# VectorE's order at the loop's start and in the norm changed, V's bias folded through Wo, and V's copy moved to ScalarE

## The chip, the cores and the metric

One Trainium2 chip (trn2), one core. The metric is device microseconds of one execution; the kernel before has a median of 1428.5 us over three runs (1427.0 to 1428.92).

## The reference

Eight batches of 1024 tokens by 256 are treated alike:

```
xn = layernorm(x)
# _L0_attn_ref(xn): 16 heads, window W = 64, band |i - j| <= W
q, k, v = xn @ Wq + bq, xn @ Wk + bk, xn @ Wv + bv
attn = softmax(where(mask, einsum('bnqhd,bnkhd->bhnqk', q, kc) * scale, -1e9))
a = einsum('bhnqk,bnkhd->bnqhd', attn, vc).reshape(b, s, d) @ Wo + bo
h = layer_norm(a + xn, g1, b1)
attn_out = layer_norm(gelu(h @ W1 + c1) @ W2 + c2 + h, g2, b2)
# _L0_ffn_ref(xn): the expert with the largest gate value
chosen = argmax(xn @ gate_w.T)
ffn_out = xn + expert_w[chosen] @ xn
out = x + attn_out + ffn_out
```

## The kernel before

The five engines run programs written out by hand, each with its own order, held together by semaphores. A batch is one **turn**, and each turn also prepares the next batch. P is 128, T = 8 is the number of token tiles of a batch, and a turn goes through these stages:

- **The loop**, 32 steps `k` (`STEPS`). In a step TensorE makes two transposed scores (`scores_t`, L1233), ScalarE takes their exponentials (L1026), GpSimd masks the band (`band`, L489 and L494; in steps 22 to 27 VectorE does the second half), and two steps later TensorE multiplies with V (`values`, L1320). In between stands work for the next batch: in steps 1 to 13 the rest of the second form of the scores (`scores`, L1226 and L1241), of which VectorE takes the row maxima (`maxima`, L753); `max_cols` (L758), which copies transposed maxima; the norm of x, that is `rstd` on GpSimd (L424), xn tiles on VectorE (L655, two in each step from `XN_AT`), transposes on TensorE (from `XT_AT`), xn_high on ScalarE (L985) and xn_low on VectorE (L662); and the products for Q and K in thirds, from step `QK_AT` = 12.
- **The stage behind the loop** (`b_stage`). For each of the tiles of the next batch TensorE makes V and the gate values in one product (L1131 to L1134), ScalarE copies the gate values (`gate_out`, L1000) and VectorE writes V with its bias (`v_out`, L679). For the present batch VectorE normalizes the attention output (L771, L775), TensorE transposes it and multiplies by Wo (L1351, L1359), VectorE adds the residual (`b_sum`, L780) and collects the norm's statistics; two halves get their rstd on GpSimd (L434) and a shift (`n1_shift`, L797).
- **The norm and W1** (`d_stage`). The normalized tiles are transposed (L1140), split by ScalarE into a high part (`n1_high`, L990) and by VectorE into a low one (`n1_low`, L668), and 16 W1 units follow on TensorE (L1131, L1132, L1134), each with a gelu on ScalarE (L1082, L1040) and `gelu_low` on VectorE (L849). A unit from the fourth on waits for the gelu_low three units ahead of it. Between them stands the routing of the next batch: `one_hot` (L686 to L699), ranks (L1186, L1189), `routing_tiles` (L707 to L716), `routing_positions` (L721 to L728), `routing_experts` (L732 to L737), and `send`, eight indirect scatters of rows that GpSimd issues (L527). Scores of the next batch come at the units in `W1_STEPS`.
- **W2 and the sorted tiles** (`d_stage`, second part). Eight W2 tiles (L1396, L1397, L1400) beside the expert products of the next batch (sorted by `send`; transposes L1201). VectorE sums and takes statistics of each output tile (`f_stats`: L826, L626, L832, L834), GpSimd computes its rstd (L427), VectorE finishes it (`f_out`: L838, L843). At the end come `keep_positions` (L740) and `c1_stage` (L639 and L641: mean and variance of all tiles of the batch after the next).

GpSimd's order around the loop's start is the one to follow: eight rstd of one column each (L427), then the rstd of eight columns for the next batch (L424), then the masks of step 0.

```
XN_AT = 2
XT_AT = XN_AT + 4
QK_AT = T + 4
RES_AT = XN_AT + 6
```

## Time and profile before

| | |
|---|---|
| median of three runs | 1428.5 us (1427.0 to 1428.92) |
| the profiled execution | 1426.5 us, span 1424.8 us |
| mean granted clock of TensorE | 0.952 |
| TensorE busy | 1181.1 us (83%) |
| VectorE busy | 896.6 us (63%) |
| ScalarE busy | 731.0 us (51%) |
| GpSimd busy | 680.5 us (48%) |

The span is the time from the first to the last instruction of the profiled execution. Busy shares are means over stages that differ much, so the rows below are read by stage. A line number is that of the kernel before; a number in brackets behind a row of a timeline is the idle time of that engine just ahead of it, with what ended it. The turns are alike; turn 1, the second batch, goes from 310.8 to 472.2 us.

### The profile page before, as it was taken

To read this page: it belongs to the slowest core of one execution; us is meant where nothing else is said; L and a number is where in the kernel's file an instruction comes from. 1 tells how busy PE (TensorE), PEld (TensorE's weight loads), DVE (VectorE), ACT (ScalarE), POOL (GpSimd) and SP (SyncE) were. 2 spreads that over 40 slices of the span, in tenths; PEclk is the share of its full clock that TensorE was granted. 3 is DMA by queue.
4 is the path that set the end of the run, shared out by engine and by line. 5 is a ranking of instruction groups with operands and counts; after the bars stand their busy time and mean duration, and the time that the engine had idled before them with its cause. 6 is when DMAs were issued, how large, how long until landed. Compare 5 with 4: busy or idle time off the path is not lost.

```text
span 1424.8 us, 32139 instructions
## 1 busy us (share of the span) xinstructions
PE 1181.1 (83%) x11720; PEld 712.4 (50%) x11720; DVE 896.6 (63%) x2159; ACT 731.0 (51%) x1434; POOL 680.5 (48%) x864
## 2 busy tenths in 40 slices
PE   0626888889979898898979899798988898798887
PEld 0314435564637446474546545374455645365356
DVE  8664727675568735676467745687376754676355
ACT  1312664537563574536654375535845375545762
POOL 6320665427650464506752366505754267414861
PEclk9958999999999998999999999999999999999989
DMA  8594377235933377234953359334772349413010
GB/s 258 138 214 137 98 160 152 76 113 123 205 112 105 119 155 141 71 120 121 192 137 96 117 126 161 111 105 132 160 157 73 115 109 204 127 50 102 6 26 31
DMA packets 126231, 176.44 MB, mean 124 GB/s; under 512 B 11104, under 2 KB 95968, under 8 KB 122976
## 3 DMA queue, kind: packets, MB, share of 16 engines
q1 hardware_dynamic: 103168, 132.43, 33.6%
q0 software_dynamic: 22912, 41.95, 16.5%
q8 instruction: 100, 1.64, 0.5%
q14 instruction: 51, 0.42, 0.1%
HBM read 82.85 MB, written 85.07 MB: 118 GB/s over the span
## 4 chain that ended last, share of the span: by engine, by line
PE 59%; DVE 13%; issue 11%; POOL 6%; ACT 4%; DMA 3%; another core or an unknown queue 2%; SPq 0%; DVEq 0%; POOLq 0%; ACTq 0%
PE bank L1320 8%; PE bank L1233 8%; PE bank L1131 6%; PE bank L1132 5%; PE bank L1134 5%; PE bank L1226 4%; PE bank L1400 3%; DVE m_sb L753 3%; PE bank L1396 3%; PE bank L1397 3%; PE bank L1201 2%; DMA ys_dram<-xn 2%; PE bank L1359 2%; PE bank L1165 2%
## 5 line engine op out<-in xcount | busy, mean ns | idle before, releaser
L1026 ACT ACTIVATE pool<-bank 128x512 f32<-128x512 f32 x512 | 289.2, 599 | 141.8 <-PE bank L1233 139.9
L753 DVE TENSOR_REDUCE m_sb<-bank 128x2 f32<-128x384 f32 x512 | 261.4, 552 | 88.4 <-PE bank L1241 81.7
L489 POOL TENSOR_SCALAR_AFFINE_SELECT pool<-pool 128x512 f32<-128x512 f32 x256 | 191.3, 747 | 137.9 <-ACT pool L1026 137.9
L1233 PE MATMUL bank<-q_s,k_s 128*128 128x256 f16 x1024 | 189.2, 283 | 10.5 <-ACT pool L1026 4.5
L427 POOL TENSOR_TENSOR rs<-ve,neghalf 128x1 f32<-128x1 f32 x64 | 36.8, 575 | 335.8 <-DVE ve L834 335.8
L1320 PE MATMUL bank<-pool,v_a 128*32 128x256 f32 (+2 forms) x2560 | 165.4, 349 | 23.5 <-POOL pool L494 15.8
L1226 PE MATMUL bank<-k_s,q_s 48*64 48x192 f16 x2048 | 96.7, 264 | 82.1 <-DVE m_sb L753 69.2
L1233 PEld LDWEIGHTS bank<-q_s,k_s 128*128 128x128 f16 x1024 | 79.4, 99 | 141.4 <-issue 103.2
L1012 ACT ACTIVATE xn<-bank 128x256 f32<-128x256 f32 x120 | 46.1, 384 | 192.1 <-PE bank L1134 181.4
L494 POOL TENSOR_SCALAR_AFFINE_SELECT pool<-pool 128x512 f32<-128x512 f32 x208 | 141.1, 678 | 0.0
L849 DVE TENSOR_TENSOR pool<-bank,pool 128x512 f16<-128x512 f32 x128 | 88.3, 690 | 82.4 <-ACT pool L1040 56.9
L1082 ACT ACTIVATE bank<-bank,c1c 128x512 f32<-128x512 f32 x128 | 84.7, 662 | 93.8 <-PE bank L1134 60.7
L1131 PE MATMUL bank<-tr_h,w_h 128*128 128x512 f16 x256 | 101.0, 394 | 32.1 <-DVE tr_l L668 18.5
L1226 PEld LDWEIGHTS bank<-k_s,q_s 48*64 48x64 f16 x2048 | 40.9, 107 | 154.6 <-issue 154.5
L1396 PE MATMUL bank<-w_h,pool 128*128 128x256 f16 x512 | 115.6, 273 | 0.0
L1397 PE MATMUL bank<-w_l,pool 128*128 128x256 f16 x512 | 115.6, 272 | 0.0
L674 DVE SCALAR_TENSOR_TENSOR pool<-bank,bqk,pool 128x512 f16<-128x512 f32 x64 | 48.0, 749 | 104.6 <-ACT pool L995 104.6
L540 POOL DMA_INDIRECT res_r<-ys_dram,pos_y x64 | 99.7, 1558 | 18.4 <-issue 18.4
L1132 PE MATMUL bank<-tr_l,w_h 128*128 128x512 f16 x256 | 100.6, 393 | 0.0
L1320 PEld LDWEIGHTS bank<-pool,v_a 128*32 128x32 f32 x2560 | 54.9, 111 | 87.7 <-issue 45.6
L527 POOL DMA_INDIRECT xs_dram<-xn,pos x64 | 63.2, 988 | 50.5 <-DVE pos L728 33.1
L1134 PE MATMUL bank<-tr_h,w_l 128*128 128x512 f16 x256 | 79.4, 393 | 0.0
(160 smaller groups left out, 2413.7 us busy)
## 6 DMA issues: line engine op xcount, KB each, us to landing
pair_dram<-pool SPq DMA_DIRECT2D x96, 256.0 KB
xn<-xs_dram SPq DMA_DIRECT2D x40, 384.0 KB, 3.8
ys_dram<-xn SPq DMA_DIRECT2D x120, 128.0 KB, 1.8
q_s<-pair_dram SPq DMA_DIRECT2D x32, 384.0 KB, 6.1
k_s<-pair_dram SPq DMA_DIRECT2D x32, 384.0 KB, 8.1
x_sb<-in_L_attn_x SPq DMA_DIRECT2D x8, 1024.0 KB, 6.1
res_dram<-in_L_attn_x SPq DMA_DIRECT2D x8, 1024.0 KB, 7.3
res_dram<-xn POOLq DMA_DIRECT2D x8, 1024.0 KB, 8.0
```

What stands on the lines that cost most here:

```text
L489: nc.gpsimd.affine_select(out=p, in_=p, compare_op=ALU.is_ge, fill=0.0, base=0, pattern=[[0, 4], [1, 2 * W]], channel_multiplier=-1).then_ ...
L494: nc.gpsimd.affine_select(out=p, in_=p, compare_op=ALU.is_ge, fill=0.0, base=0, pattern=[[0, 4], [-1, 2 * W]], channel_multiplier=1).then_ ...
L753: nc.vector.tensor_reduce(m_sb[:, 4 * g + par:4 * g + 4:2, t], SB[par][:, 0:2 * WIN].rearrange("p (h c) -> p h c", h=2), AX.X, ALU.max).th ...
L1026: nc.scalar.activation(prob[:, (k + 2) % 3, par::2, :], TB[par][:, :].rearrange("p (h q) -> p h q", h=2), ACT.Exp, scale=EXP_SCALE).then_i ...
L1131: nc.tensor.matmul(dst, lh[c], rh[c], start=start and c == 0, stop=False)
L1132: nc.tensor.matmul(dst, lh[c], rl[c], start=False, stop=False)
L1134: mm = nc.tensor.matmul(dst, ll[c], rh[c], start=False, stop=stop and c == n - 1)
L1226: return nc.tensor.matmul(out[W * n:W * n + W, i * WIN:i * WIN + WIN], q_s[r, 2 * h + par, q:q + W], k_s[r, h, q - W:q + 2 * W], start=i = ...
L1233: return nc.tensor.matmul(out[:, i * QW:i * QW + QW], k_s[:, h, W + t * P:W + t * P + P], q_s[:, 2 * h + par, t * P:t * P + QW], start=Tru ...
L1320: mm = nc.tensor.matmul(OB[hf][32 * hl:32 * hl + 32, a - hf * HALF:z - hf * HALF], v_a[:, t, 4 * g + hl, :], prob[:, (k + 2) % 3, hl, q0:q ...
L1396: nc.tensor.matmul(dst, gH[hf][:, f, s], w2_h[:, f], start=f == 0, stop=False)
L1397: nc.tensor.matmul(dst, gH[hf][:, f, s], w2_l[:, f], start=False, stop=False)
```

## The change

- **At the loop's start.** The xn tiles go from steps 2 to 5 to steps 4 to 7, their transposes from 6 to 9 to 8 to 11; the residual DMA goes from step 8 to 9. GpSimd's rstd for the next batch goes from ahead of step 0's masks to behind step 2's. The last tile's `f_out` goes into step 1, `keep_positions` and `c1_stage` into step 2. `f_stats` is split into `f_sum` and the rest, and for the last tile the maxima stand between the two.
- **V.** ScalarE copies V (scaled by 1/WS) right behind the gate values; VectorE's `v_out` is gone. The bias of V is not added to V: in the prologue bv @ Wo is added to bo (the softmax weights of a row sum to one), with two transposes, two fp32 products, a copy and an addition.
- **In the norm and W1.** `n1_shift(1)` and `one_hot` go behind the first two `n1_low`, `routing_tiles` behind the first `gelu_low`, the third and fourth `n1_low`, `routing_positions` and `maxima(1)` behind that. TensorE takes ranks, the later n1 transposes and scores 1 behind unit 1 instead of unit 0, ScalarE the later n1_high at unit 2 instead of 1, and `W1_STEPS` is 2, 4, ... 14, 15 instead of 1, 3, ... 15.

```diff
-MAX_AT = {10: 2, 16: 3}
+MAX_AT = {11: 2, 16: 3}
...
-    XN_AT = 2
+    XN_AT = 4
...
-    RES_AT = XN_AT + 6
+    RES_AT = XN_AT + 5
...
-    W1_STEPS = range(1, 2 * FC, 2)
+    W1_STEPS = [*range(2, 2 * FC, 2), 2 * FC - 1]
...
             def turn(b, last):
-                if not last:
-                    rstd(b + 1, 0, ve0, rs0)
                 for k in range(STEPS):
                     band(b, k)
+                    if k == XN_AT - 2 and not last:
+                        rstd(b + 1, 0, ve0, rs0)
...
+                dve.wait_ge(prep_mm.sem, 2)
+                step(nc.vector.tensor_copy(bvb.rearrange("p c q -> p (c q)"), MB[1][:, 0:D]))
+                assert done == N_PREP_BV
+                dve.wait_ge(prep_mm.sem, 3)
+                step(nc.vector.tensor_tensor(bc[:, 0], bc[:, 0], OB[1][:, 0:D], ALU.add))
...
                         normalize(b, s)
-                        if not last:
-                            v_out(b + 1, s)
...
                 n1_stats(b, 1)
-                if not last:
-                    one_hot(b + 1)
-                n1_shift(b, 1)
...
             def d_stage(b, last):
                 for u in range(2):
                     n1_low(b, u)
+                n1_shift(b, 1)
                 if not last:
+                    one_hot(b + 1)
                     maxima(b + 1, 0)
-                    routing_tiles(b + 1)
-                for u in range(2, 4):
-                    n1_low(b, u)
-                if not last:
-                    routing_positions(b + 1)
-                    maxima(b + 1, 1)
                 for u in range(2 * FC):
                     gelu_low(b, u)
-                    if u == 0 and not last:
+                    if u == 0:
+                        if not last:
+                            routing_tiles(b + 1)
+                        for i in range(2, 4):
+                            n1_low(b, i)
+                        if not last:
+                            routing_positions(b + 1)
+                            maxima(b + 1, 1)
+                    if u == 1 and not last:
                         routing_experts(b + 1)
...
+                    f_sum(b, t)
+                    if not last and t == T - 1:
+                        max_cols(b + 1, 1)
+                        maxima(b + 1, LEAD - T + t)
                     f_stats(b, t)
-                    if not last:
-                        if t in (1, 7):
-                            max_cols(b + 1, t // 7)
+                    if not last and t < T - 1:
+                        if t == 1:
+                            max_cols(b + 1, 0)
                         maxima(b + 1, LEAD - T + t)
-                    f_out(b, t)
-                if not last:
-                    keep_positions(b + 1)
-                if b < NB - 2:
-                    c1_stage(b + 2)
+                    if last or t < T - 1:
+                        f_out(b, t)
...
+                    if k == 1 and b:
+                        f_out(b - 1, T - 1)
+                    if k == 2:
+                        keep_positions(b)
+                        if not last:
+                            c1_stage(b + 1)
...
-            def gate_out(b, t):
+            def v_out(b, t):
                 act.wait_ge(v_ps.sem, v_ps.at(b, t + 1))
                 nc.scalar.activation(sc[:, t, :], VB[t % 2][:, D:D + E], ACT.Copy).then_inc(sc_ev.sem, 1)
+                nc.scalar.activation(v_a[:, t, :, 0:HD], VB[t % 2][:, 0:D].rearrange("p (h d) -> p h d", h=H),
+                                     ACT.Copy, scale=1.0 / WS).then_inc(v_ev.sem, 1)
```

How the instructions stand, in three places. First VectorE at the end of a turn, from the last output tile on, before:

```order
L826 SCALAR_TENSOR_TENSOR xn<-bank,pool 128x256
L626 BN_STATS st<-xn 128x6
L832 BN_AGGR mv<-st 128x2
L834 TENSOR_SCALAR ve<-mv 128x1
L758 TENSOR_SCALAR mT<-bank 32x128
L753 TENSOR_REDUCE m_sb<-bank 128x2 x2
L838 SCALAR_TENSOR_TENSOR xn<-xn,mv,bc 128x256
L843 SCALAR_TENSOR_TENSOR res_r<-xn,rs,res_r 128x256
L740 CAST pos_y<-posf 128x8
L639 BN_AGGR mv<-st 128x2 x8
L641 TENSOR_SCALAR ve<-mv 128x8
L753 TENSOR_REDUCE m_sb<-bank 128x2 x4
```

and now:

```order
L820 SCALAR_TENSOR_TENSOR xn<-bank,pool 128x256
L758 TENSOR_SCALAR mT<-bank 32x128
L753 TENSOR_REDUCE m_sb<-bank 128x2 x2
L632 BN_STATS st<-xn 128x6
L828 BN_AGGR mv<-st 128x2
L830 TENSOR_SCALAR ve<-mv 128x1
L753 TENSOR_REDUCE m_sb<-bank 128x2 x2
L834 SCALAR_TENSOR_TENSOR xn<-xn,mv,bc 128x256
L839 SCALAR_TENSOR_TENSOR res_r<-xn,rs,res_r 128x256
L753 TENSOR_REDUCE m_sb<-bank 128x2 x2
L740 CAST pos_y<-posf 128x8
L645 BN_AGGR mv<-st 128x2 x8
```

The maxima moved ahead of the last tile's statistics, its finish (now L834, L839) and the next batch's statistics (now L645) behind one and two more pairs of maxima. Second GpSimd at the same place, before:

```order
L427 TENSOR_TENSOR rs<-ve,neghalf 128x1 x8
L424 TENSOR_TENSOR rs<-ve,neghalf 128x8
L489 AFFINE_SELECT pool<-pool 128x4x128
L494 AFFINE_SELECT pool<-pool 128x4x128
L489 AFFINE_SELECT pool<-pool 128x4x128
```

and now:

```order
L428 TENSOR_TENSOR rs<-ve,neghalf 128x1 x8
L490 AFFINE_SELECT pool<-pool 128x4x128
L495 AFFINE_SELECT pool<-pool 128x4x128
L490 AFFINE_SELECT pool<-pool 128x4x128
L495 AFFINE_SELECT pool<-pool 128x4x128
L490 AFFINE_SELECT pool<-pool 128x4x128
L495 AFFINE_SELECT pool<-pool 128x4x128
L425 TENSOR_TENSOR rs<-ve,neghalf 128x8
```

The rstd over eight columns moved behind three pairs of masks. Third VectorE where the norm passes into W1, before:

```order
L792 TENSOR_SCALAR ve<-mv 128x4
L686 TENSOR_REDUCE mx<-sc 128x8
L688 TENSOR_TENSOR oh<-sc,mx 128x64
L692 TENSOR_TENSOR oh<-oh,iota 128x64
L694 TENSOR_REDUCE mx<-oh 128x8
L696 TENSOR_TENSOR oh<-iota,mx 128x64
L699 CAST oh<-oh 128x64
L797 SCALAR_TENSOR_TENSOR nm<-mv,rs 128x4
L668 TENSOR_TENSOR tr_l<-bank,tr_h 128x512 x2
L753 TENSOR_REDUCE m_sb<-bank 128x2 x2
L707 TENSOR_TENSOR oh<-bank,full 128x64
```

and now:

```order
L792 TENSOR_SCALAR ve<-mv 128x4
L674 TENSOR_TENSOR tr_l<-bank,tr_h 128x512 x2
L797 SCALAR_TENSOR_TENSOR nm<-mv,rs 128x4
L686 TENSOR_REDUCE mx<-sc 128x8
L688 TENSOR_TENSOR oh<-sc,mx 128x64
L692 TENSOR_TENSOR oh<-oh,iota 128x64
L694 TENSOR_REDUCE mx<-oh 128x8
L696 TENSOR_TENSOR oh<-iota,mx 128x64
L699 CAST oh<-oh 128x64
L753 TENSOR_REDUCE m_sb<-bank 128x2 x2
L845 TENSOR_TENSOR pool<-bank,pool 128x512
L707 TENSOR_TENSOR oh<-bank,full 128x64
```

n1_low (now L674) moved ahead of the shift and of one_hot, and a gelu_low (now L845) stands ahead of routing_tiles.

## Rows read from the trace of the kernel before

**Rows 1.** The page, the chain that ended last, shares of the span by engine.

```profile
PE 59%; DVE 13%; issue 11%; POOL 6%; ACT 4%; DMA 3%; another core or an unknown queue 2%; SPq 0%; DVEq 0%; POOLq 0%; ACTq 0%
```

**Rows 2.** Busy times by stage, turn 1: engines' busy us (instructions), clock, DMA.

```profile
core 0: us, PE busy (x) PEld busy (x) DVE busy (x) ACT busy (x) POOL busy (x), PEclk, DMA share, GB/s
310.80:317.90 7.10, 2.90 (x43) 1.41 (x40) 5.88 (x24) 3.26 (x6) 3.46 (x5) 0.99 0.46 159
317.90:338.20 20.30, 19.38 (x275) 9.62 (x275) 15.61 (x31) 13.90 (x26) 14.50 (x23) 0.92 0.57 152
...
372.70:381.20 8.50, 7.49 (x67) 6.25 (x64) 4.13 (x13) 2.04 (x8) 7.29 (x5) 1.00 0.99 202
381.20:389.70 8.50, 8.50 (x58) 7.40 (x57) 7.12 (x22) 3.50 (x10) 4.85 (x4) 1.00 1.23 180
389.70:397.50 7.80, 4.35 (x32) 2.66 (x32) 6.74 (x27) 4.78 (x10) 2.06 (x2) 1.00 0.53 141
397.50:418.30 20.80, 14.38 (x125) 6.58 (x125) 12.85 (x31) 11.50 (x20) 13.79 (x17) 1.00 0.53 143
```

**Rows 3.** The table of waits: engine, line, releaser: us, times, longest.

```profile
POOL rs L424 <- DVE ve L641: 26.5, 7, 12.0
```

**Rows 4.** Timeline of VectorE from the loop's start of turn 1: start, us.

```profile
313.59 0.48 DVE L843 SCALAR_TENSOR_TENSOR res_r<-xn,rs,res_r 128x256 f32<-128x256 f32 x1
...
314.74 0.17 DVE L641 TENSOR_SCALAR ve<-mv 128x8 f32<-128x8 f32 x1
...
321.49 0.84 DVE L655 TENSOR_SCALAR xn<-x_sb,rs,nm 128x256 f32<-128x256 f32 x2
322.42 1.02 DVE L753 TENSOR_REDUCE m_sb<-bank 128x2 f32<-128x384 f32 x2
```

**Rows 5.** Timeline of GpSimd, the loop's start of turn 1.

```profile
314.99 1.65 POOL L424 TENSOR_TENSOR rs<-ve,neghalf 128x8 f32<-128x8 f32 x1 [2.42 <-DVE ve L641]
316.60 0.63 POOL L489 TENSOR_SCALAR_AFFINE_SELECT pool<-pool 128x512 f32<-128x512 f32 x1
```

**Rows 6.** Timeline of TensorE, from the loop's start of turn 1.

```profile
310.83 0.61 PE L1233 MATMUL bank<-q_s,k_s 128*128 128x256 f16 x4
...
317.88 0.86 PE L1320 MATMUL bank<-pool,v_a 128*32 128x192 f32 x8 [1.35 <-POOL pool L494]
...
323.99 0.64 PE L1320 MATMUL bank<-pool,v_a 128*32 128x192 f32 x16
```

**Rows 7.** Timeline of TensorE, the loop's start of the last turn.

```profile
1297.77 0.61 PE L1233 MATMUL bank<-q_s,k_s 128*128 128x256 f16 x4
...
1303.14 0.53 PE L1320 MATMUL bank<-pool,v_a 128*32 128x192 f32 x8
...
1308.52 0.59 PE L1320 MATMUL bank<-pool,v_a 128*32 128x192 f32 x12
```

**Rows 8.** Timeline of TensorE in the stage behind the loop, turn 1.

```profile
380.26 0.29 PE L1131 MATMUL bank<-wvg_h,tr_h 128*128 128x264 f16 x1 [0.49 <-DVE v_a L679]
```

**Rows 9.** The page's costliest groups: ScalarE copies of 128x256 out of PSUM.

```profile
L1012 ACT ACTIVATE xn<-bank 128x256 f32<-128x256 f32 x120 | 46.1, 384 | 192.1 <-PE bank L1134 181.4
```

**Rows 10.** Timeline of VectorE where the norm passes into W1, turn 1.

```profile
394.69 0.21 DVE L686 TENSOR_REDUCE mx<-sc 128x8 f32<-128x64 f32 x1
...
396.15 1.28 DVE L668 TENSOR_TENSOR tr_l<-bank,tr_h 128x512 f16<-128x512 f32 x2
```

**Rows 11.** Timeline of GpSimd, the first of the eight scatters of turn 1.

```profile
403.32 1.07 POOL L527 DMA_INDIRECT xs_dram<-xn,pos  x1 [3.50 <-DVE pos L728]
```

**Rows 12.** Timeline of ScalarE while the scatters run, turn 1.

```profile
411.96 0.66 ACT L1082 ACTIVATE bank<-bank,c1c 128x512 f32<-128x512 f32 x1 [3.88 <-remote]
...
414.82 0.66 ACT L1082 ACTIVATE bank<-bank,c1c 128x512 f32<-128x512 f32 x1 [1.56 <-remote]
```

**Rows 13.** Timeline of TensorE at the end of the prologue.

```profile
111.06 0.69 PE L1201 MATMUL bank<-ident,xn 128*128 128x128 f32 x2 [4.31 <-DMA xn<-xs_dram]
```

**Rows 14.** Busy times behind the loop's start: turn 1 and the last turn.

```profile
317.60:321.00 3.40, 3.12 (x32) 1.17 (x32) 1.75 (x5) 1.09 (x2) 3.11 (x6) 0.51 0.20 60
1303.20:1310.00 6.80, 5.86 (x100) 2.96 (x101) 4.10 (x8) 3.67 (x7) 3.66 (x7) 1.00 0.45 138
```

More of the change, by code:

```diff
@@ L179, in build @@
         ys = xn[:, 2 * RUN:T, :]
+        bvb = g32[:, 0, 0:D].rearrange("p (c q) -> p c q", c=DC)
         attn = g32[:, 0, :].rearrange("p (s d) -> p s d", s=2)
@@ L675, in qk_low @@
                                                in1=qk_h[:, o, s], op0=ALU.add, op1=ALU.subtract).then_inc(qk_lo.sem, 1)
-            def v_out(b, t):
-                dve.wait_ge(sc_ev.sem, sc_ev.at(b, t + 1))
-                nc.vector.scalar_tensor_tensor(
-                    out=v_a[:, t, :, 0:HD], in0=VB[t % 2][:, 0:D].rearrange("p (h d) -> p h d", h=H),
-                    scalar=1.0 / WS, in1=bc[:, 1, :].rearrange("p (h d) -> p h d", h=H),
-                    op0=ALU.mult, op1=ALU.add).then_inc(v_ev.sem, 1)
             def one_hot(b):
+                dve.wait_ge(sc_ev.sem, sc_ev.at(b, T))
                 nc.vector.tensor_reduce(mx8[:, 0, :], sc[:, :, :], AX.X, ALU.max).then_inc(onehot.sem, 1)
@@ L814, in b_stage, with f_sum @@
                 n1_stats(b, 1)
-                if not last:
-                    one_hot(b + 1)
-                n1_shift(b, 1)
             def f_tile(t):
                 return n1[:, t, :] if t < T - 1 else xs[:, 2 * RUN - 1, :]
+            def f_sum(b, t):
+                dve.wait_ge(f_ps.sem, f_ps.at(b, t + 1))
+                nc.vector.scalar_tensor_tensor(out=f_tile(t), in0=OB[t % 2][:, 0:D], scalar=1.0 / WS, in1=n1[:, t, :],
+                                               op0=ALU.mult, op1=ALU.add).then_inc(r2.sem, 1)
             def f_stats(b, t):
-                f = f_tile(t)
-                dve.wait_ge(f_ps.sem, f_ps.at(b, t + 1))
-                nc.vector.scalar_tensor_tensor(out=f, in0=OB[t % 2][:, 0:D], scalar=1.0 / WS, in1=n1[:, t, :],
-                                               op0=ALU.mult, op1=ALU.add).then_inc(r2.sem, 1)
                 dve.wait_ge(r2.sem, r2.at(b, t + 1))
-                bn(b, 2, t, f, bn2, t)
+                bn(b, 2, t, f_tile(t), bn2, t)
                 dve.wait_ge(bn2.sem, bn2.at(b, t + 1))
@@ L922, in _ @@
                 qk_low(0, u)
-            dve.wait_ge(pprep.sem, N_PPREP_V)
-            for t in range(T):
-                v_out(0, t)
             dve.wait_ge(pprep.sem, N_PPREP)
@@ L1058, in turn @@
                     if s < T and not last:
-                        gate_out(b + 1, s)
+                        v_out(b + 1, s)
                     if s == T - 1:
@@ L1074, in turn @@
                 for u in range(2 * FC):
-                    if u == 1:
+                    if u == 2:
                         for i in range(2, 4):
@@ L1098, in _ @@
                 qk_high(0, u)
+            act.wait_ge(pprep.sem, N_PPREP_V)
             for t in range(T):
-                gate_out(0, t)
+                v_out(0, t)
             weights_b()
@@ L1124, in b1_w1, with bv_columns, bv_wo @@
                                               start=(c == 0), stop=(c == DC - 1))
+                mm.then_inc(prep_mm.sem, 1)
+            def bv_columns():
+                for c in range(DC):
+                    mm = nc.tensor.transpose(MB[1][:, c * P:c * P + P], bc[:, 1, c * P:c * P + P], ident[:, :])
+                mm.then_inc(prep_mm.sem, 1)
+            def bv_wo():
+                pe.wait_ge(prep.sem, N_PREP_BV)
+                for c in range(DC):
+                    mm = nc.tensor.matmul(OB[1][:, 0:D], bvb[:, c, :], wo[:, c, :], start=c == 0, stop=c == DC - 1)
                 mm.then_inc(prep_mm.sem, 1)
@@ L1409, in d_stage @@
                     w1_unit(b, u, last)
-                    if u == 0:
+                    if u == 1:
                         if not last:
@@ L1474, in _ @@
             b1_w1()
+            bv_columns()
             pe.wait_ge(pprep.sem, N_PPREP)
             ranks(0, first=True)
+            bv_wo()
             pe.wait_ge(prep.sem, N_PREP_EX)
@@ L1495 @@
 N_PPREP_V, N_PPREP = 6, 28
-N_PREP_Z, N_PREP_A, N_PREP_W1, N_PREP_EX, N_PREP_D, N_PREP = 2, 9, 12, 14, 15, 31
+N_PREP_Z, N_PREP_A, N_PREP_BV, N_PREP_W1, N_PREP_EX, N_PREP_D, N_PREP = 2, 9, 11, 14, 16, 17, 33
 _INS = ["L0_attn_x", "L0_attn_Wq", "L0_attn_bq", "L0_attn_Wk", "L0_attn_bk", "L0_attn_Wv", "L0_attn_bv", "L0_attn_Wo",
```

2 lines of the change are left out of this document (removed).

## The prediction

> **What bounds the kernel now.** I read the page's chain of waits first [rows 1]: 59% of the chain that ended last is TensorE's own work, with 13% VectorE, 11% issue and 6% GpSimd. TensorE sets the time, and a change pays only where TensorE stands still. Where that is, the busy times by stage show [rows 2], taken for turn 1 (the second of the eight batches). In the loop's start TensorE has 2.90 us of work in 7.10. In the loop behind it 19.38 of 20.30 us are busy, at a granted clock of 0.92. In the first half of the stage behind the loop it works 7.49 of 8.50, in the second half 8.50 of 8.50, in the tail of that stage 4.35 of 7.80, and in the W1 stretch, during which GpSimd scatters rows, 14.38 of 20.80. The change touches all of them, the full one too.
>
> Then the table of waits [rows 3]: GpSimd's rstd over eight columns (L424) waited 7 times for VectorE's variance (L641), 26.5 us in all, the longest 12.0. That wait is one that the change takes out of the way. The loop's start is read in the timelines of VectorE [rows 4], GpSimd [rows 5] and TensorE [rows 6], and set against the last turn's loop [rows 7], which has no next batch and so neither this rstd, nor the statistics ahead of it, nor xn tiles.
>
> **The change part by part.** Terms are per turn; seven of the eight turns have a next batch and carry them.
>
> *Loop start, what is gained.* VectorE's last output tile (L843) starts at 313.59 and the next batch's statistics end with L641 at 314.74 [rows 4]; GpSimd sits 2.42 us for that, computes rstd for 1.65, and masks step 0 only from 316.60 [rows 5]. TensorE's first values product starts at 317.88 and the fourth at 323.99, 7.05 and 13.16 us behind the loop's first score at 310.83 [rows 6]. In the change the statistics lie in step 2 and the rstd behind step 2's masks, so both leave the head of GpSimd's queue. Step 0's masks then wait only for the one-column rstd of the last tile, which ends now where GpSimd's idle time begins, at 312.57 (314.99 less 2.42). That tile's statistics will stand behind the transposed maxima and a pair of maxima (1.02 for the pair in rows 4), so it ends about 1.3 later, at 313.9: masks 2.7 us earlier. The other measure is the last turn, where the fourth values product comes 10.75 behind the first score (1308.52 less 1297.77) [rows 7], 2.4 earlier than here. I take **2.4**, since a later product counts for the rest of the loop and the first only for the start.
>
> *Loop start, what is given back.* The rstd's 1.65 is still GpSimd's, now between the masks of steps 2 and 3. A mask instruction takes 0.63 [rows 5], a step has two; the last turn's steps are 1.79 long (1303.14 to 1308.52 is three) [rows 7], so each leaves GpSimd 0.53 and the buffers ahead cover most of it: 0 to 0.6 lost, I take 0.2. The four xn pairs (L655, 0.84 for two tiles) move from steps 2 to 5 to steps 4 to 7. Each stands on VectorE with a pair of maxima of 1.02, together 1.86 against 1.79 [rows 4, 7], and the first no longer hides in the stall: 0.1 to 0.6, I take 0.3. The transposes follow in steps 8 to 11 while the QK thirds stay at step 12: two steps of slack are gone, and the first third follows the last xn_low by less than a step. I bound that wait by nothing and by an xn_low behind a pair of maxima, some 1.7, and take 0.5. In sum 1.0 is given back (0.1 to 2.9) and **1.4 stays** (−0.5 to 2.3). GpSimd's residual DMA goes one step later, in the same order; nobody waits for it within a step. SyncE's order is unchanged.
>
> *The stage behind the loop.* In the first half each V tile waits for the V copy in VectorE's queue, 0.49 us at a time [rows 8], because that copy stands behind a normalization that itself waits for TensorE. A copy of this shape out of PSUM takes ScalarE 0.38 [rows 9], it stands behind no such wait there, and ScalarE is busy 2.04 of the 8.50 us [rows 2]. Two such waits are about the 1.01 that TensorE idles here, and they go. In the second half TensorE is full: nothing can be gained, and ScalarE, busy 3.50 of 8.50, has room for four copies (1.5). In the tail VectorE works 6.74 of 7.80 us; relieved of its last copies it arrives a little earlier, 0.5. **Together 1.5** (1.0 to 1.8). If ScalarE's copy came late after all, the wait of 0.49 would stand there under its name.
>
> *The W1 stretch.* VectorE's one_hot and n1_shift, from 394.69 to 396.15, step behind n1_low [rows 10]: W1 starts up to 1.46 earlier, I take 1.0, as ScalarE's n1_high comes ahead of n1_low. Against it routing_tiles now stands behind gelu_low, and n1_low(2,3) behind a later n1_high, so the positions, the maxima behind them and the scatter come 1.3 to 1.9 later. Scores 2 wait for those maxima now and go on doing so. While the eight scatters run, TensorE's results reach ScalarE late: ScalarE stood 3.88 us until 411.96 and got its next result at 414.82 [rows 12], 8.64 and 11.50 us behind the first scatter at 403.32 [rows 11]. This train moves with the scatter, so what W1 wins in front it mostly loses there. The pairs of scores come one unit later, so the last two stand at neighbouring units, the second behind the maxima of the first, some 0.8. **Net −0.5** (−1.4 to 1.6).
>
> *Prologue.* Two transposes, two fp32 products and two VectorE steps come in; eight V copies go from VectorE to ScalarE. All lies ahead of a wait of 4.31 us of TensorE for the sorted tiles at 111.06 [rows 13], so I cost it at nothing; without that cover it would be some 2 us, once. The bias costs nothing per turn: bo already arrives by a fill DMA.
>
> The sum is 1.4 + 1.5 − 0.5 = 2.4 per turn, 16.8 over seven. Against the profiled execution (1426.5) that is 1409.7; the median of the three runs (1428.5) is 2.0 higher, so I forecast **1411.5**.
>
> **Rivals.** *The loop's gain is kept whole, and the clock adds to it.* Behind the stall TensorE's granted clock is 0.51 from 317.60 to 321.00 [rows 14], the lower of its two levels, 1.2 GHz, after a start of 2.90 busy us in 7.10. The last turn's shorter start is followed by 1.00 [rows 14]. The 2.4 holds what this costs in part; over the whole loop stretch it is 0.08 times 20.30, 1.6. If the clock stays up and half of that comes on top, 0.8, and nothing is given back, the turn gains 2.4 + 0.8 + 1.5 − 0.5 = 4.2, seven turns 29, and the time is **1399**. For it: the last turn. Against it: what comes first in the loop afterwards is VectorE's xn chain, which a faster TensorE does not shorten.
> The Trainium skill ("TensorE: Matmul & The Clock Gate", section "HAM oscillation — how this bites in real kernels") says that a gap in TensorE's work makes the clock gate throttle it, and that the work behind the gap starts cold. The two rows agree with it; by this rule the time would go towards this rival's.
>
> *Slower: the scatter holds up more of TensorE's results.* Place: the W1 stretch. Each late result comes 2.86 us behind the one before (414.82 less 411.96) [rows 12]. W1 is about 1.4 further ahead when the train begins; if two more of the results on which the next unit depends fall into it, 5.7 is lost less that 1.4: −4.3 in place of −0.5. A turn loses 1.4, and the time is **1438**. It decides from the point at which a unit that a later one needs has not reported when the results turn late. For it: the train already makes most of the 6.4 idle us. Against it: the scatter has the same eight instructions, so the train should keep its length and only shift.
>
> *No effect.* If the xn chain is tight (the loop at −0.5) and W1 at its lower bound (−1.4), the 1.5 of the other stage is eaten: −0.4 per turn, **1431**; half of these losses, about 1425. For it: TensorE idles only 0.92 us in the loop [rows 2], so work pushed into it is paid nearly in full.
>
> **How the numbers follow.** A measurement of this kernel tells about 0.2% from no change, 2.9 us. Forecast, 1403 to 1421: 0.60. First rival, near 1399: 0.15. No effect, 1422 to 1432, of which half lies within the bound: 0.13. Slower, near 1438: 0.09; 0.03 for what I have not seen. Faster by over 0.2% thus 0.80, within 0.07, slower 0.13. The range leaves out most of the slower rival and the far half of the first: **1397 to 1430**.
>
> **What would show each step right or wrong.** Right: the masks of step 0 start about 3 us behind the loop's first score rather than 5.8 (316.60 less 310.83); the eight-column rstd stands between the third and fourth pair of masks; no V tile in the first half behind the loop waits over 0.2 us for the V copy. Wrong in the loop: TensorE waits for xn_low before step 12 by over a microsecond. Wrong in W1: the stretch from the first n1 transposes to the last unit is over 1.5 us longer, with more or longer remote waits of ScalarE. The forecast falls if the train of late results lengthens, or if the clock behind the loop's start stays at full and the given-back terms do not come.

## The result, and the profile after

| | before | changed |
|---|---|---|
| median of ten runs | 1429.06 us (1423.85 to 1438.9) | 1399.38 us (1391.5 to 1402.67) |
| the profiled execution | 1426.5 us, span 1424.8 | 1395.5 us, span 1393.7 |
| mean granted clock | 0.952 | 0.962 |
| TensorE busy | 1181.1 us (83%) | 1170.7 us (84%) |

The ratio is 0.9777, with a 95% interval of 0.975 to 0.9805: 29.7 us between the medians, 31.1 between the two profiled spans. The forecast was 16.8 less, to 1411.5 in a range of 1397 to 1430; the measured time lies near the lower end of that range.

The stretches of the changed kernel that answer to rows 2, which are of turn 1 of the kernel before: the loop's start and the loop up to the eleventh values product in turn 1, then the stage behind the loop and the head of W1 in turn 2 (columns as in rows 2):

```profile
302.96:307.27 4.31, 2.85 (x41) 1.32 (x37) 3.38 (x10) 3.26 (x6) 2.13 (x4) 1.00 0.10 34
307.27:329.11 21.84, 18.34 (x280) 9.36 (x276) 17.74 (x45) 13.85 (x26) 16.20 (x24) 1.00 0.65 183
...
527.10:534.04 6.94, 6.94 (x66) 6.40 (x63) 2.86 (x9) 3.41 (x13) 6.03 (x4) 1.00 0.97 219
534.04:542.54 8.50, 8.35 (x57) 7.15 (x56) 6.03 (x20) 4.32 (x13) 6.18 (x4) 1.00 1.24 166
542.54:548.80 6.26, 4.42 (x33) 3.03 (x33) 5.28 (x19) 3.56 (x8) 2.06 (x2) 1.00 0.83 159
548.80:569.60 20.80, 15.83 (x116) 7.16 (x117) 12.58 (x35) 11.53 (x21) 11.59 (x13) 0.92 0.48 130
```

The loop's start takes 4.31 us where it took 7.10, with the same 2.9 us of TensorE's work in it. The loop behind it takes 1.54 longer for the same ten products although the clock is at 1.00 instead of 0.92: TensorE stands idle there for 3.5 us, where it was 0.92. In the first half of the stage behind the loop TensorE is full, 6.94 of 6.94. In the W1 stretch it works 15.83 of 20.80 where it worked 14.38, but at a clock of 0.92 instead of 1.00 and on 116 instructions instead of 125, so it gets no more done there. (Turn 1 has the shortest whole W1 stretch of the kernel before, 32.98 us; the mean of turns 0 to 6 is 34.38.)

The start in the timelines of GpSimd and, in the second fence, of TensorE (turn 1, as rows 5 and 6):

```profile
305.65 0.64 POOL L490 TENSOR_SCALAR_AFFINE_SELECT pool<-pool 128x512 f32<-128x512 f32 x1
...
309.87 1.66 POOL L425 TENSOR_TENSOR rs<-ve,neghalf 128x8 f32<-128x8 f32 x1 [0.27 <-DVE ve L647]
```

```profile
302.96 0.61 PE L1251 MATMUL bank<-q_s,k_s 128*128 128x256 f16 x4
...
307.27 0.53 PE L1338 MATMUL bank<-pool,v_a 128*32 128x192 f32 x8
...
313.10 0.64 PE L1338 MATMUL bank<-pool,v_a 128*32 128x192 f32 x16
...
315.23 0.36 PE L1244 MATMUL bank<-k_s,q_s 48*64 48x192 f16 x8 [0.94 <-DVE m_sb L753]
...
325.79 0.27 PE L1295 MATMUL bank<-ident,m_sb 128*32 128x128 f32 x1 [0.42 <-DVE tr_l L668]
...
327.96 0.39 PE L1183 MATMUL bank<-tr_h,wqk_h 128*128 128x512 f16 x1 [0.54 <-DVE tr_l L668]
...
331.05 0.64 PE L1338 MATMUL bank<-pool,v_a 128*32 128x192 f32 x16
```

The masks of step 0 start 2.69 us behind the first score (305.65 less 302.96) instead of 5.77, and the rstd waits 0.27 instead of 2.42. The fourth values product comes 10.14 behind the first score, where it was 13.16 [rows 6]. Then the lead melts: the twelfth product, which starts at 331.05, is at 28.09; before it started at 340.15, which is 29.32. In between TensorE waits for xn_low twice, 0.42 and 0.54, as the xn chain now ends right ahead of its users. The larger part of its 3.5 idle us, 2.54 in six waits, is for the row maxima; ahead of the longest, 0.94 at 315.23, the maxima stand behind the first pair of xn tiles in VectorE's queue.

W1, in the timelines of GpSimd, ScalarE and TensorE (turn 2; as rows 11 and 12, and the last pair of scores behind unit 15):

```profile
556.82 1.08 POOL L528 DMA_INDIRECT xs_dram<-xn,pos  x1 [4.50 <-DVE pos L728]
```

```profile
566.84 0.66 ACT L1086 ACTIVATE bank<-bank,c1c 128x512 f32<-128x512 f32 x1 [3.88 <-remote]
568.32 0.66 ACT L1086 ACTIVATE bank<-bank,c1c 128x512 f32<-128x512 f32 x1 [0.20 <-PE bank L1152]
```

```profile
584.00 0.36 PE L1244 MATMUL bank<-k_s,q_s 48*64 48x192 f16 x8 [1.33 <-DVE m_sb L753]
```

W1 starts at 548.80, so the first scatter comes 8.02 behind it, where it was 5.83 (403.32 less 397.49, the end of the tail in rows 2). One late result holds ScalarE up (10.02 behind the scatter), the next one comes on time. Such a wait is listed as remote: the profile shows no instruction that ended it. The table of waits has it for all turns, before and after:

```profile
ACT bank L1082 <- remote: 32.8, 13, 3.9
```

```profile
ACT bank L1086 <- remote: 11.4, 5, 3.9
```

**By stage.** For this table the starts of a few matmuls were taken from the whole timeline of TensorE in one profiled run of each kernel: the first score of the loop, its twelfth and last values product, the first and the end of the last Wo product, the first W1 product and the end of the last, the next loop's first score. Each number is a mean over turns 0 to 6, in us; the ratio is that to the kernel before on the same chip.

| kernel | ratio (95%) | to 12th product | whole loop | to first Wo | Wo | to W1 | W1 | W2 to next loop |
|---|---|---|---|---|---|---|---|---|
| before | 1 | 29.72 | 64.52 | 8.89 | 11.76 | 4.36 | 34.38 | 40.99 |
| changed | 0.978 (0.975 to 0.981) | 28.88 | 62.73 | 7.36 | 11.51 | 3.25 | 34.35 | 41.55 |
| e1 loop part | 0.989 (0.986 to 0.992) | 29.25 | 62.99 | 8.89 | 11.76 | 4.36 | 34.40 | 41.07 |
| e2 V part | 0.993 (0.991 to 0.996) | 29.56 | 64.55 | 7.36 | 11.51 | 4.39 | 34.96 | 40.85 |
| e3 norm and W1 | 0.997 (0.995 to 0.999) | 29.80 | 64.49 | 8.91 | 11.75 | 3.25 | 34.95 | 41.60 |
| e4 busy start | 0.992 (0.989 to 0.995) | 28.67 | 62.63 | 9.63 | 11.75 | 4.35 | 34.61 | 40.85 |
| e5 | 0.973 (0.969 to 0.977) | 28.31 | 63.15 | 7.40 | 11.50 | 3.25 | 33.82 | 41.53 |
| e6 | 0.976 (0.971 to 0.980) | 28.65 | 61.96 | 7.36 | 11.51 | 3.25 | 34.29 | 41.05 |
| e7 | 0.979 (0.972 to 0.986) | 29.50 | 64.41 | 8.95 | 11.76 | 4.36 | 29.26 | 41.25 |
| e8 | 0.979 (0.974 to 0.983) | 28.85 | 62.66 | 7.37 | 11.50 | 4.40 | 34.01 | 41.10 |
| e9 | 0.975 (0.971 to 0.979) | 29.14 | 62.80 | 7.37 | 11.50 | 3.25 | 33.84 | 40.74 |
| e10 | 0.965 (0.962 to 0.969) | 28.68 | 60.79 | 7.51 | 11.50 | 3.25 | 34.24 | 40.67 |
| e11 | 0.965 (0.960 to 0.969) | 28.51 | 62.44 | 7.37 | 11.50 | 3.25 | 31.72 | 40.79 |
| e12 | 0.949 (0.946 to 0.952) | 28.05 | 60.81 | 7.51 | 11.51 | 3.25 | 31.14 | 40.59 |

From before to changed the seven turns give 12.5 us in the loop (1.79 each), 12.5 in the two stretches up to the end of Wo (1.53 and 0.25), 7.8 ahead of W1 (1.11), nothing in W1, and lose 3.9 behind it (0.56). With 1.7 in the last turn and 0.4 ahead of the first that is the 31.1 of the spans.

The loop's gain has two parts. Up to the twelfth product it is 0.84 a turn, 5.9 us in all. Behind it TensorE runs the same instructions in both kernels, and what differs is mainly idle time that the profile puts under "issue" (it shows nothing that TensorE waits for) and the lower clock that follows some of it. From the twelfth product to the last, turns 0 and 5 of the kernel before (columns as in rows 2):

```profile
171.61:210.65 39.04, 33.36 (x341) 15.06 (x338) 11.90 (x19) 27.78 (x50) 23.61 (x33) 0.91 0.66 130
998.93:1030.37 31.44, 30.77 (x341) 14.58 (x338) 11.89 (x19) 27.43 (x50) 23.61 (x33) 1.00 0.73 161
```

and turn 1 of the changed one:

```profile
331.05:362.79 31.74, 30.77 (x341) 14.56 (x337) 11.89 (x19) 27.43 (x50) 23.60 (x33) 1.00 0.71 160
```

An undisturbed turn takes 31.44 there before and 31.74 now. What the seven turns take beyond that is 23.5 us before and 14.8 now. This difference, 8.7 us, less seven times 0.30, is the rest of the loop's gain. No step of the change lies there, so that this part comes from the change is not shown.

### The profile page after: what moved, and what is told of

Its sections match the earlier page's. It is cut to its first block, busy times and chain, and to the rows that moved or that the text cites. A ratio compares the mean times of both kernels' runs of the same rounds, so it can differ in the third digit from the quotient of the medians.

```text
span 1393.7 us, 32153 instructions
## 1 busy us (share of the span) xinstructions
PE 1170.7 (84%) x11726; PEld 710.5 (51%) x11726; DVE 873.8 (63%) x2097; ACT 745.6 (53%) x1498; POOL 681.9 (49%) x864
## 3 DMA queue, kind: packets, MB, share of 16 engines
q1 hardware_dynamic: 103168, 132.43, 33.9%
q8 instruction: 100, 1.64, 0.5%
## 4 chain that ended last, share of the span: by engine, by line
PE 58%; DVE 12%; ACT 9%; issue 8%; POOL 4%; DMA 1%; DVEq 0%; POOLq 0%; SPq 0%; another core or an unknown queue 0%; ACTq 0%
PE bank L1338 6%; PE bank L1251 6%; PE bank L1149 6%; PE bank L1152 6%; PE bank L1150 6%; DVE m_sb L753 5%; PE bank L1244 4%; PE bank L1418 4%; PE bank L1415 3%; PE bank L1414 3%; PE bank L1219 2%; ACT pool L1030 2%; ACT pool L981 2%; PE bank L1377 2%; PE bank L1259 2%
## 5 line engine op out<-in xcount | busy, mean ns | idle before, releaser
L490 POOL TENSOR_SCALAR_AFFINE_SELECT pool<-pool 128x512 f32<-128x512 f32 x256 | 198.3, 779 | 169.4 <-ACT pool L1030 129.2
L1251 PE MATMUL bank<-q_s,k_s 128*128 128x256 f16 x1024 | 185.0, 276 | 9.8 <-ACT pool L1030 4.5
L1338 PE MATMUL bank<-pool,v_a 128*32 128x256 f32 (+2 forms) x2560 | 159.9, 338 | 14.9 <-POOL pool L495 8.3
L495 POOL TENSOR_SCALAR_AFFINE_SELECT pool<-pool 128x512 f32<-128x512 f32 x208 | 147.5, 714 | 0.0
L845 DVE TENSOR_TENSOR pool<-bank,pool 128x512 f16<-128x512 f32 x128 | 88.3, 690 | 94.0 <-ACT pool L1044 72.1
L1149 PE MATMUL bank<-tr_h,w_h 128*128 128x512 f16 x256 | 103.8, 406 | 24.6 <-DVE pool L845 15.0
```

The costliest lines, as they stand in the source:

```text
L490: nc.gpsimd.affine_select(out=p, in_=p, compare_op=ALU.is_ge, fill=0.0, base=0, pattern=[[0, 4], [1, 2 * W]], channel_multiplier=-1).then_ ...
L495: nc.gpsimd.affine_select(out=p, in_=p, compare_op=ALU.is_ge, fill=0.0, base=0, pattern=[[0, 4], [-1, 2 * W]], channel_multiplier=1).then_ ...
L1149: nc.tensor.matmul(dst, lh[c], rh[c], start=start and c == 0, stop=False)
L1251: return nc.tensor.matmul(out[:, i * QW:i * QW + QW], k_s[:, h, W + t * P:W + t * P + P], q_s[:, 2 * h + par, t * P:t * P + QW], start=Tru ...
L1338: mm = nc.tensor.matmul(OB[hf][32 * hl:32 * hl + 32, a - hf * HALF:z - hf * HALF], v_a[:, t, 4 * g + hl, :], prob[:, (k + 2) % 3, hl, q0:q ...
```

## The experiments

The theory was that the three parts of the change add up. The first rival was that the clock is the gain, the second that the third part pays only together with the second. The first four kernels take the parts apart.

**e1**, the loop's start alone:

```diff
-    XN_AT = 2
+    XN_AT = 4
...
-                if not last:
-                    rstd(b + 1, 0, ve0, rs0)
...
+                    if k == XN_AT - 2 and not last:
+                        rstd(b + 1, 0, ve0, rs0)
...
+                        c1_stage(b + 1)
```

> Only the first part of the change: the loop's start (xn tiles in steps 4 to 7, rstd behind step 2's masks, the last tile's finish and the statistics inside the loop). Theory: the parts of the change add up, and this part is worth about 1.6 us in a turn with a next batch and 1.7 in the last, 11 to 13 us in all, 1416 to 1418, with the fourth values product about 10.2 behind the first score instead of 13.2 to 13.9, and some 2 us given back by step 13. Rival: this part carries nearly the whole gain of 30 us, since the clock no longer drops; then about 1402.

Measured: 1416.84 us, 0.9891 (0.986 to 0.9922), some 16 us. The parts do not collapse into this one. At the twelfth product 0.47 a turn is left. Of the 10.7 us by which its seven loops are shorter, 4.9 are idle time under issue (16.2 us before, 11.3 here, in times of over 0.9 us).

**e2**, V alone:

```diff
-                        if not last:
-                            v_out(b + 1, s)
...
+                nc.scalar.activation(v_a[:, t, :, 0:HD], VB[t % 2][:, 0:D].rearrange("p (h d) -> p h d", h=H),
+                                     ACT.Copy, scale=1.0 / WS).then_inc(v_ev.sem, 1)
```

> Only the second part: V's copy on ScalarE, its bias through Wo. Theory: 2.0 us a turn from the first V tile to the end of the last Wo product (1.5 of it by the waits of V tiles for the copy), seven turns 14, so about 1415. As the prediction put it, 1.5 a turn, 1418.5. Rival: the V copy is worth little by itself and only frees VectorE for the other parts, then 1425 or more.

Measured: 0.9933 (0.9905 to 0.996), 6 to 14 us. In the stages it is 1.53 to the first Wo and 0.25 in Wo, as in the changed kernel: it works by itself. Its W1 stretch is 0.58 longer, nearly all of it in one turn (39.11 us in turn 4, at a clock of 0.84).

**e3**, norm and W1 alone:

```diff
-                if not last:
-                    one_hot(b + 1)
-                n1_shift(b, 1)
...
-    W1_STEPS = range(1, 2 * FC, 2)
+    W1_STEPS = [*range(2, 2 * FC, 2), 2 * FC - 1]
```

> Only the third part: the order of norm and W1. Theory from the trace of the changed kernel: W1 starts about 1.1 us earlier and its stretch is no longer than before, because one of the two late results that hold ScalarE up is gone, so 1.0 a turn, about 1422. As the prediction put it the scatter comes later and takes back more than that: 0.5 a turn lost, about 1432.

Measured: 0.9972 (0.9951 to 0.9993), a gain of 1 to 7 us. W1 starts 1.11 earlier; its stretch is 0.57 longer and 0.61 goes behind it, so that in the stages nothing is left. The loss of 0.5 a turn that the prediction had expected lies outside the interval. The three ratios multiplied give 0.980, the changed kernel has 0.978: within the intervals the parts add.

**e4**, the kernel before with its clock held up at the loop's start:

```diff
+                    if k == 2 and b and not last:
+                        keep_busy(6)
                     if 1 <= k and k - 1 + LEAD < STEPS:
                         scores(b, k - 1 + LEAD)
+                    if k == 2 and b and not last:
+                        keep_busy(4)
...
+            def keep_busy(n):
+                for _ in range(n):
+                    nc.tensor.matmul(MB[0][:, :], wqk_h[:, 0, 0:P], wqk_h[:, 0, 0:HALF], start=True, stop=True)
```

> The kernel before, with ten matmuls of 128x512 added in each loop's start of turns 1 to 6, six ahead of the scores of step 2 and four ahead of the first values product, where TensorE stands idle (their result is overwritten unread). Theory: a part of what the loop's start gains is the clock. If the added work keeps it at full, the second to fourth values products come 0.7 to 1.3 earlier against the first, 4 to 8 us in all, 1421 to 1425, with the first values product unmoved at 7.05. Rival: the clock is worth nothing, as VectorE and GpSimd set the pace there; then 1429, clock up and the later products unmoved.

The busy times behind the loop's start of turn 1, which answer to rows 14, and TensorE's timeline from the first score of this loop:

```profile
318.60:322.00 3.40, 2.90 (x48) 1.37 (x48) 2.78 (x7) 1.73 (x4) 3.40 (x7) 1.00 0.18 56
```

```profile
311.84 0.61 PE L1233 MATMUL bank<-q_s,k_s 128*128 128x256 f16 x4
...
318.89 0.53 PE L1324 MATMUL bank<-pool,v_a 128*32 128x192 f32 x8 [0.38 <-POOL pool L494]
...
324.20 0.64 PE L1324 MATMUL bank<-pool,v_a 128*32 128x192 f32 x16
...
340.25 0.64 PE L1324 MATMUL bank<-pool,v_a 128*32 128x192 f32 x16
```

The clock is at 1.00 where it was 0.51; up to the twelfth product it is 1.00 in all of turns 1 to 6, where it was 0.89 to 0.94. The first product stays at 7.05, the fourth is at 12.36 instead of 13.16, the twelfth at 28.41 instead of 29.32. In turns 2, 4 and 6 it is at 28.41 too, in turns 3 and 5, with idle time under issue ahead of it, at 29.0 and 29.7; before it is at 29.3 to 30.0 in turns 1 to 5. The run is 0.9922 (0.9894 to 0.995), 7 to 15 us, where 4 to 8 were expected. So work that is thrown away, put into the stall, brings the twelfth product to within 0.3 us of where the changed kernel has it in its undisturbed turns (28.1). At the loop's last product the two are level: 59.75 behind the first score in turn 1 of e4, 59.83 in turn 1 of the changed kernel. Of what the new order of the loop's start wins, the clock is the part that lasts.

**e5**, on the changed kernel:

```diff
-MAX_AT = {11: 2, 16: 3}
+MAX_AT = {7: 2, 16: 3}
...
-                if g == 2 and b < NB - 1:
-                    pe.wait_ge(xT_l.sem, xT_l.at(b + 1, 3))
...
-                if u == 1 and not first:
-                    pe.wait_ge(mT_ev.sem, mT_ev.at(b - 1, 2))
+                if u < 2 and not first:
+                    pe.wait_ge(mT_ev.sem, mT_ev.at(b - 1, 3 - u))
```

> The changed kernel, with the copy of the third group of transposed maxima in step 7 instead of 11 (its maxima are done in step 6; the transposes of xn, which share the bank, wait for it). In the changed kernel TensorE waits 0.42 us for xn_low there and 0.54 once more before the first QK third. Theory: the loop's given-back part consists of such waits; without the first of them values product 11 comes 0.4 to 0.7 earlier (28.1 to 27.5), 3 to 5 us in all, ratio to the kernel before about 0.975 where the change has 0.978. Rival: VectorE's queue is the limit there, the wait moves to the first third, and product 11 stays at 28.1.

Measured: 0.973 (0.9689 to 0.9771). In the turns that nothing else disturbs the twelfth product is at 27.78, 0.3 earlier than with the wait, where 0.4 to 0.7 was expected. The direction is as expected; the run can't tell it from the change, and the mean loop is not shorter (63.15 against 62.73), as idle time under issue is larger (15.0 us against 13.2).

**e6**, on the changed kernel:

```diff
-    W1_STEPS = [*range(2, 2 * FC, 2), 2 * FC - 1]
+    W1_STEPS = [2, 4, 6, 8, 9, 11, 13, 15]
```

> The changed kernel, with the pairs of scores at units 2, 4, 6, 8, 9, 11, 13, 15 instead of 2, 4, ... 14, 15. Theory: the last pair, right behind unit 15, waits 1.33 us for the maxima of the pair at unit 14, and that is the one cost of the third part; spread out, the stretch from W1's end to the next loop's first score falls from 41.5 to 40.9, 0.6 a turn, 4 us in all, ratio about 0.975. Rival: the neighbouring pairs at 8 and 9 pay the same in the middle of W1, and the stretch of W1 grows by as much.

Measured: 0.9758 (0.9714 to 0.9801). The stretch behind W1 falls from 41.55 to 41.05, W1 itself stays (34.29): the cost of the neighbouring pairs at the end was real, about 0.5 a turn.

**e7**, on the kernel before, with the scatters of turns 0 to 6 taken away. The rows stay unsorted, so this kernel leaves out the sorting by expert:

```diff
-                    nc.gpsimd.indirect_dma_start(out=xs_dram[:, :], out_offset=bass.IndirectOffsetOnAxis(ap=pos[:, t:t + 1], axis=0),
-                                                 in_=xn[:, t, :], in_offset=None).then_inc(scat.sem, 16)
...
+                    for t in range(T):
+                        sp.dma_start(xs_dram[t * P:t * P + P, :], xn[:, t, :]).then_inc(plain.sem, 16)
```

> The kernel before, with GpSimd's eight indirect scatters of turns 0 to 6 replaced by eight plain stores that SyncE issues (the rows go unsorted, so the expert part is computed from the wrong rows). Theory: TensorE's results come late to ScalarE and VectorE because GpSimd issues scatters meanwhile; without them ScalarE has no wait of 1.5 to 3.9 us under the name remote in W1, and the W1 stretch of 34.4 falls by 3 us or more, to about 31, some 20 us in all. Rival: the late results come from the writes of the rows themselves or from something else in that stretch; then the waits stay, and the stretch stays within 1 us of 34.4.

The head of W1, to be set against the last line of rows 2:

```profile
393.40:414.20 20.80, 19.05 (x150) 8.76 (x151) 15.26 (x35) 13.65 (x23) 12.01 (x17) 0.92 0.54 149
```

TensorE works 19.05 of 20.80 us. No wait of ScalarE under the name remote is left in any turn, the W1 stretch is 29.26, 5.1 less, and the run 0.9792 (0.9724 to 0.9861). As many rows of the same size are written, by stores of another engine: what holds the results up is the scatters on GpSimd, not that rows are written. (The median is of two executions.)

**e8**, the first two parts without the third (e1 and e2 together):

> The first two parts of the change without the third (the order of norm and W1 as before). Theory: the parts add, so it is the sum of the first two alone, 0.9891 and 0.9933, a ratio of 0.982, and the third brings the rest to 0.978. Rival: the third part works only together with V's copy (it needs the early tail), then the ratio is above 0.984; or it brings nothing at all, then it is 0.978.

Measured: 0.9785 (0.9737 to 0.9834), which holds the expected sum, 0.982, and also the full change; 0.984 and more, the sign that the third part pays only together with V's copy, lies outside. By stages the third part brings 1.15 ahead of W1 and costs 0.34 in W1 and 0.45 behind it, some 2 us over the run: next to the two others it can't be told from nothing.

**e9**, e5 and e6 together, and **e10**, the same with a busy start:

```diff
+                    if k in (2, 3) and not last:
+                        keep_busy(3)
                     if 1 <= k and k - 1 + LEAD < STEPS:
                         scores(b, k - 1 + LEAD)
```

> The changed kernel with both single edits that came out better: the third group's maxima copied in step 7, and the pairs of scores at units 2, 4, 6, 8, 9, 11, 13, 15. Theory: the two lie in different stages and add: values product 11 at 27.8 instead of 28.1, the stretch from W1's end to the next loop at 41.0 instead of 41.5, so 1 us or a little less a turn against the change, 6 us, a ratio of 0.972 to the kernel before. Rival: no better than one of them alone, 0.975.

> The same, with three matmuls of 128x512 added in steps 2 and 3 of each loop with a next batch, ahead of the scores, where TensorE stands some 0.7 us idle (their result is overwritten unread). Theory: in the changed kernel the clock still falls behind the loop's start in two of eight turns; with the added work it holds in all, which is worth about 0.3 to 1 us in those turns, 1 us in all, not to be told from no change: ratio 0.970 to 0.972. Rival: the added matmuls stand in front of the scores that VectorE waits for, 0.2 to 0.6 a turn lost, ratio 0.973 to 0.975.

e9 is 0.975 (0.9712 to 0.9787): not better than either edit alone, as its rival had it. e10 is 0.9653 (0.9617 to 0.969), 14 us better than e9, where about 1 was expected. Its loop is 2.0 us shorter per turn, three quarters of that behind the twelfth product, where no matmul was added. Of the 14 us, 8.9 are idle time under issue that went (9.9 us in e9, 1.0 in e10); the last section has it.

**e11**, e9 with the scatters apart:

```diff
                     nc.gpsimd.indirect_dma_start(out=xs_dram[:, :], out_offset=bass.IndirectOffsetOnAxis(ap=pos[:, t:t + 1], axis=0),
                                                  in_=xn[:, t, :], in_offset=None).then_inc(scat.sem, 16)
+                    nc.gpsimd.tensor_tensor(n1[:, t, :], n1[:, t, :], bc[:, 4, :], ALU.mult).then_inc(h_rdy.sem, 1)
```

> The kernel of e9, with GpSimd's eight scatters no longer back to back: behind each stands one of the eight multiplications of the residual, so a scatter starts every 2.0 us instead of 1.28. Without scatters the W1 stretch was 5.1 us shorter. Theory: results come late as long as scatters are being issued, so the train lasts until 15 us behind the first scatter instead of 11.5, and the W1 stretch grows by 1 to 3 us, ratio 0.98 to 0.99. Rival: what counts is how densely scatters follow one another; with gaps the results come through, the stretch falls by 2 to 4 us, ratio 0.952 to 0.962.

GpSimd's timeline and ScalarE's, from the first scatter of turn 2:

```profile
550.48 1.08 POOL L520 DMA_INDIRECT xs_dram<-xn,pos  x1 [4.43 <-DVE pos L744]
551.58 0.74 POOL L522 TENSOR_TENSOR pool<-pool,bc 128x256 f32<-128x256 f32 x1
552.50 1.01 POOL L520 DMA_INDIRECT xs_dram<-xn,pos  x1 [0.18 <-issue]
```

```profile
555.63 0.66 ACT L1102 ACTIVATE bank<-bank,c1c 128x512 f32<-128x512 f32 x1 [0.51 <-PE bank L1168]
557.43 0.66 ACT L1102 ACTIVATE bank<-bank,c1c 128x512 f32<-128x512 f32 x1 [0.51 <-PE bank L1168]
558.73 0.66 ACT L1102 ACTIVATE bank<-bank,c1c 128x512 f32<-128x512 f32 x1
560.63 0.66 ACT L1102 ACTIVATE bank<-bank,c1c 128x512 f32<-128x512 f32 x1 [0.61 <-issue]
```

The rival holds: a scatter every 1.9 us instead of 1.28, and ScalarE gets its results while they run, in these rows with waits of 0.5 to 0.6. No remote wait is left, the W1 stretch is 31.72 instead of 33.84, at the lower end of the 2 to 4 us of the rival, and the run 0.9646 (0.9603 to 0.969), a little slower than its 0.952 to 0.962. My theory, that the train lasts as long as the scatters, falls: it is how densely they follow one another. What it is in GpSimd that dense scatters block was not tried.

**e12**, e10 and e11 together:

> The spread scatters and the six added matmuls of each loop's start together. The added matmuls alone brought 1% where the clock explains 1 to 2 us; in that run TensorE's idle times under the name issue in the loop (9.9 us over 0.9 us each in the kernel without them, each beginning where a 16 KB block of instructions is fetched) were nearly gone. Theory: which point of the program a block ends at decides that, and the spread scatters change nothing in TensorE's program, so the idle times stay gone and the gains add: a mean loop of 60.8 up to the last values product, W1 at 31.7, ratio 0.955. Rival: the idle times fall by chance, here as often as elsewhere; then the loop is at 62.4 again and the ratio at 0.9646.

Measured: 1354.92 us, 0.9491 (0.946 to 0.9522), where 0.955 was expected. The loop is at 60.81 and the W1 stretch at 31.14, so the gains add: against e9 the profiled spans are 13.8 us shorter in e10, 18.6 in e11 and 33.9 here. This version beats both kernels.

## Why the prediction came out as it did

**The loop's start: mechanism and sign right, the term given back too small, the sum near by luck.** The masks came 2.69 behind the first score (about 3 forecast), the rstd stands behind three pairs of masks, and the gain at the fourth product is 3.0 in turn 1 where 2.4 was taken. Of it 1.8 was given back by the twelfth product in that turn, where 1.0 was forecast, by the two waits for xn_low (0.42 and 0.54, in sum a little under the microsecond that was named as the mark of an error) and by the longer waits for the maxima, which share VectorE with the xn tiles. Over the seven turns 0.84 each is left at the twelfth product and, as the undisturbed rest of the loop is 0.30 longer, some 0.5 at its end, where 1.4 was forecast. That the whole loop gained 1.79 against 1.4 is luck: the other 8.7 us are mainly idle time under issue and the clock behind it, for which the prediction had no term. The forecast counted the clock only as it stood in turn 1; in four of the others it had been lower (0.89 up to the twelfth product instead of 0.94), and e4 shows that it is what lasts.

**The first rival's mechanism was at work.** The clock did hold: behind the start it is 1.00 in turn 1 (in turns 3 and 5 it still fell, to a mean of 0.94 and 0.95 up to the twelfth product), and the mean clock rose from 0.952 to 0.962. The time, 1399, is the rival's number, but not by its sum: the loop did not keep its gain whole. The rule cited there, of the Trainium skill ("TensorE: Matmul & The Clock Gate", "HAM oscillation — how this bites in real kernels"), is borne out by e4: with work put into the gap, the stretch behind it runs at 1.00 instead of 0.51.

**The stage behind the loop: right, somewhat small.** 1.78 a turn against 1.5. Two waits of 0.49 were counted, 1.0; the stretch to the first Wo became 1.53 shorter. A wait's row understates it: the idle time is counted from the modelled end of the matmuls ahead. The transposes ahead of the waiting V tile at 380.26 start at 379.17 and take 0.60 by their row, which with 0.49 makes 380.26; where nothing waits, the next V tile starts 0.44 behind them (the transposes at 382.03 are followed at 382.46). So each of the two waits cost 0.65, and 0.19 at V tile 2 comes to it, 1.49 in all. The tail gave 0.25 where 0.5 was taken.

**The W1 stretch: the step that failed.** W1 did start 1.11 earlier (1.0 forecast), and the last pair of scores did cost 0.5 to 0.6 (0.8 forecast). The step that failed is "what W1 wins in front it mostly loses there", 0.7 by the forecast's own sum (1.0 less 0.8 less 0.7 is −0.5). The scatter came 2.2 later in the stretch, and yet the stretch is as long as before, 34.35 against 34.38; it is 0.34 longer than in e8, and in e3 0.57 longer than before. So the term of −0.5 a turn came out at +0.6 against the kernel before, at +0.4 against e8 and at nothing in e3. At +0.6 it is 7.6 us of the 14.3 by which the spans' gain exceeded the forecast. Kernels with the same order in W1 differ by as much (34.01 in e8, 34.96 in e2), so its size is not settled. Nor is the reason: the train moved with the scatter, and ScalarE has 5 remote waits in all turns instead of 13, but e9 has ten of them and a stretch of 33.84, e3 six and 34.95. The slower rival, two more results held up in every turn, did not occur.

**The rest.** The prologue cost nothing, as said (the first score of the first loop came at 143.08 instead of 143.51). The last turn, for which nothing was taken, gave 1.7: its loop's start has no eight-column rstd, but the loop became 0.7 shorter all the same, and W1 starts 1.1 earlier there too. With 2.7 us in the loop and 2.0 in the stage behind it, these make up the rest of the 14.3.

## What to carry to other kernels

A stall removed at the head of a loop is worth what is left of it where the loop's own limit takes over: compare the same product a dozen steps later, not the first one, and beyond it turns free of other idle time; here half of the loop's measured gain lay where the change does nothing. Where TensorE stands idle before a dense stretch, try first whether a few matmuls whose result is thrown away keep the clock up; here that gave most of what the reordering of the loop's start gave. And an engine that issues indirect scatters back to back can hold up results that have nothing to do with it: putting its arithmetic between them cost nothing and gave more than the third part of the change.

## What the runs showed of the hardware that was not expected

TensorE stands idle in the loop under the name issue, up to 5 us at a time: in the kernel before 16.2 us in eight such times of over 0.9 us, in the changed one 13.2 in seven, in e9 9.9 in five, in e10 1.0 in one and in e12 3.1 in two (those of W1 left out). One of e9 in TensorE's timeline, and the transfers of the stretch 507.1 to 510.2 by queue (packets, MB, share of 16 engines):

```profile
510.18 0.38 PE L1184 MATMUL bank<-tr_l,wqk_h 128*128 128x512 f16 x1 [3.00 <-issue]
```

```profile
q0 software_dynamic: 355, 0.35, 71.9%
q1 hardware_dynamic: 261, 0.49, 43.3%
q8 instruction: 1, 0.02, 1.8%
```

A packet of instructions is fetched in that stretch while the data queues are dense. The page counts 100 such packets over the span, 1.64 MB, so 16 KB each; most are fetched without a stall. Each of the twenty long stalls of the loop in before, changed and e9 has one within 3 us of its start; at 100 packets in 1425 us a moment taken at random would have one with a chance of some 0.4 (an estimate). Whose instructions a packet holds these views do not tell. That TensorE waits for them is read from the coincidence; no run tried it by itself, and why adding six matmuls to a turn moved the stalls away in e10 and e12, when ten in e4 did not, stays open. In the kernel before the granted clock is also lower behind the twelfth product in three turns with such times (0.91 in turn 0, 0.95 in turns 2 and 4). This bounds what can be told here: e9 and e10, which differ by six TensorE instructions a turn, differ by 8.9 us in these idle times, so the single edits of e5, e6 and e9 are read by stages, not by their runs, and of the gain of the change itself 8.7 us lie in them and in the clock behind them.
